# A graph network on one Trainium2 core: order of stores, weight parts and absent rows at the change of stages

**Profiler page.** How to read it: one execution, slowest core, us unless ns; L and a number is a source line. 1 busy time by engine, 2 the same in 40 slices (tenths; PEclk the granted TensorE clock), 3 DMA queues, 4 the chain that set the end, 5 groups by cost and what they waited for, 6 DMA issues and landing times.

```text
span 1133.1 us, 21237 instructions
## 1 busy us (share of the span) xinstructions
PE 1078.9 (95%) x5297; PEld 891.2 (79%) x5297; DVE 987.5 (87%) x2795; ACT 687.0 (61%) x1677; POOL 804.2 (71%) x840
## 2 busy tenths in 40 slices
PE   6999999999999999999889999999999999999996
PEld 4788777777777777777677888888888888888875
DVE  6999999999999999999977888888888888888865
ACT  3577777787777777667644455445544554554453
POOL 7777777777777777777677777777777777777610
PEclk9999999999999999999999999999999999999999
DMA  8557767767766656667877777777777777777620
GB/s 236 142 156 201 204 191 202 205 191 205 204 191 184 180 170 177 189 178 207 266 203 217 224 218 210 220 221 216 209 219 222 213 211 220 222 212 215 202 76 12
DMA packets 106088, 222.13 MB, mean 196 GB/s; under 512 B 20003, under 2 KB 57369, under 8 KB 106010
## 3 DMA queue, kind: packets, MB, share of 16 engines
q0 software_dynamic: 53408, 164.16, 50.9%
q1 hardware_dynamic: 52602, 57.11, 16.2%
HBM read 203.96 MB, written 17.23 MB: 195 GB/s over the span
## 4 chain that ended last, share of the span: by engine, by line
PE 63%; DVE 12%; POOL 10%; issue 9%; DMA 5%; ACT 1%; POOLq 0%; SPq 0%; DVEq 0%; ACTq 0%
PE ps_z L1405 27%; POOL raw L990 8%; PE ps_e L1128 7%; PE ps_s L1349 6%; PE ps_y L1405 6%; PE ps_sum L1133 4%; PE ps_sum L1135 4%; DVE msg L2182 4%; PE ps_tr L1474 3%; DVE oh L225 3%; DVE msg L2188 3%; DMA raw<-in_x,src_all 2%; PE ps_w L1228 2%; POOL grow L1051 1%; DMA grow<-table_dram,src_all 1%
## 5 line engine op out<-in xcount | busy, mean ns | idle before, releaser
L1051 POOL DMA_INDIRECT grow<-table_dram,src_all x401 | 390.1, 973 | 143.7 <-issue 118.3
L990 POOL DMA_INDIRECT raw<-in_x,src_all x399 | 379.6, 951 | 121.7 <-issue 102.8
L1405 PE MATMUL ps_z<-w_high,a 128*128 128x512 f32 x784 | 252.4, 393 | 0.5 <-DVE a L2545 0.5
L1128 PE MATMUL ps_e<-we,attr 65*128 65x256 f32 x832 | 225.1, 392 | 15.0 <-DVE msg L2188 12.5
L1133 PE MATMUL ps_sum<-msg,oh 128*128 128x512 f32 x464 | 227.3, 490 | 7.6 <-DVE msg L2188 7.1
L1677 ACT ACTIVATE msg<-raw,w_sb 128x256 fp32r<-128x256 f32 x416 | 193.1, 499 | 54.7 <-DMA raw<-in_x,src_all 47.4
L225 DVE TENSOR_SCALAR oh<-lane,rel 128x128 fp32r<-128x128 f32 x871 | 211.1, 302 | 17.3 <-DMA raw<-in_x,src_all 17.3
L1128 PEld LDWEIGHTS ps_e<-we,attr 65*128 65x128 f32 x832 | 152.5, 193 | 58.2 <-issue 34.7
L2182 DVE SCALAR_TENSOR_TENSOR msg<-raw,w_sb,msg 128x256 fp32r<-128x256 f32 x416 | 181.9, 474 | 8.3 <-ACT msg L1680 8.2
L1135 PE MATMUL ps_sum<-msg,oh 128*128 128x512 f32 x464 | 183.7, 396 | 0.0
L1908 ACT ACTIVATE aF<-ps_tr,be,g 128x128 f32<-128x128 f32 x392 | 149.9, 464 | 36.3 <-PE ps_tr L1474 34.2
(11 more groups left out here) (189 smaller groups left out, 1557.4 us busy)
## 6 DMA issues: line engine op xcount, KB each, us to landing
attr<-in_attrT SPq DMA_DIRECT2D x50, 192.0 KB, 3.9
raw<-in_x,src_all POOLq DMA_INDIRECT x416, 3.3
grow<-table_dram,src_all POOLq DMA_INDIRECT x401, 3.7
w_raw<-in_m_w SPq DMA_DIRECT2D x48, 128.0 KB
table_dram<-table SPq DMA_DIRECT2D x23, 256.0 KB, 2.9
attr<-in_attrT SPq DMA_DIRECT2D x24, 160.0 KB, 4.2
xs<-in_x SPq DMA_DIRECT2D x24, 128.0 KB
xTb<-in_xT SPq DMA_DIRECT2D x24, 128.0 KB, 2.6
```

What stands on the lines that cost most here:

```text
L990: pool.indirect_dma_start(out=raw[:, j, :], out_offset=None, in_=x, in_offset=bass.IndirectOffsetOnAxis(ap=src_all[:, q * TILES + j:q * TI ...
L1051: pool.indirect_dma_start(out=grow[:, j, :].bitcast(F32), out_offset=None, in_=table_dram, in_offset=bass.IndirectOffsetOnAxis(ap=src_all[ ...
L1128: mm = pe.matmul(ps_e[k % 3][:, (j - j0) * D:(j - j0 + 1) * D], attr[:, j * P:(j + 1) * P], we1[:, :], start=True, stop=True)
L1405: mm = pe.matmul(acc, left[a], right[b], start=False, stop=stop and a == 1, skip_group_check=True)
```

**Starting point.**

| what | value |
|---|---|
| time, median of 3 runs | 1137.17 us (1134.03 to 1137.71) |
| the profiled execution | 1134.93 us, its span 1133.1 us |
| PE busy | 1078.9 us (95%) |
| DVE busy | 987.5 us (87%) |
| POOL busy | 804.2 us (71%) |
| ACT busy | 687.0 us (61%) |
| chain that ended last | PE 63%, DVE 12%, POOL 10%, issue 9%, DMA 5%, ACT 1% |

**Computes.**

```python
# layer 0: neighbours weighted, two dense products, leaky relu, row norm
neighbor_emb = segment_sum(edge_val[:, None] * emb[edge_src], edge_dst)
out = emb @ W1.T + b1 + (neighbor_emb + neighbor_emb * emb) @ W2.T + b2
out = where(out >= 0, out, 0.2 * out); out = out / max(norm(out), 1e-12)
x1 = layernorm(x + out)
# layer 1: neighbours plus an edge network, then three dense layers
e = relu(ea @ ee_w1 + ee_b1) @ ee_w2 + ee_b2          # also a self loop with ea = 0
h = (1 + eps) * x1 + segment_sum(x1[src] + e, dst)
h = relu(ln(h @ w1 + b1, g1, be1))
h = relu(ln(h @ w2 + b2, g2, be2))
out = relu(ln(x1 + h @ w3 + b3, bn_g, bn_b))
result = layernorm(x1 + out)
```

**Modification.** It does three things, all in the stretch between the stages. (1) SyncE issues the stores of table and x1 of block 23 straight after those of block 22, ahead of block 22's `hb`, and with `put_table`, which waits only for the table to be made, in place of `store_table`, which first waits for all table and x1 stores in front to land. (2) TensorE does `add_absent(1)`, four matmuls, before the transposes of the first block rather than after the second set of gathered tiles. (3) VectorE makes the low parts of w3 (`direct_lows`, two operations) before it takes the second h (`take_h(1, ...)`) rather than after; they count on a semaphore of their own, and TensorE's third layer waits for that one.

```diff
@@ semaphores @@
+            w3_lows = m2("w3_lows")
...
-            HALVES = LAYER_2 + 2
@@ SyncE, end of the first stage @@
                 store_table(BLOCKS - 3, 0)
+                put_table(BLOCKS - 2, 1)
                 store_hb(BLOCKS - 3, 0)
-                store_table(BLOCKS - 2, 1)
                 put_table(BLOCKS - 1, 0)
                 load_bias(1)
@@ TensorE, first_block @@
                     for c in path.ahead[0:2]:
                         near_step(path, 1, c)
+                    add_absent(1)
                     turn_z(path, 0, 0, 0)
...
                     copy_highs(11, FIRST_HALVES)
-                    add_absent(1)
                     sums(path, 1, 1, 2)
@@ TensorE, late_iteration @@
                     if i == 1:
-                        pe.wait_ge(w_ready, HALVES)
+                        pe.wait_ge(w3_lows, N_SPLIT - KD - KH)
@@ VectorE, direct_lows @@
-                        dve.tensor_tensor(low_part, whole, high_part.bitcast(F32), ALU.subtract).then_inc(w_ready, 1)
+                        dve.tensor_tensor(low_part, whole, high_part.bitcast(F32), ALU.subtract).then_inc(w3_lows, 1)
@@ VectorE, first_block @@
                     make_window_lanes()
+                    direct_lows(KD + KH, N_SPLIT)
                     take_h(1, 2 * SUMS, 1)
                     weight_lows_from_copies(FIRST_HALVES + 5, LAYER_2)
-                    direct_lows(KD + KH, N_SPLIT)
                     dve.wait_ge(norms_in, 32)
```

**Effect.** About level: a run takes 0.22% less time than it did.

| | before | after |
|---|---|---|
| median | 1135.53 us (1133.0 to 1139.25, 22 runs) | 1133.63 us (1130.92 to 1134.97, 22 runs) |
| ratio | | 0.9978, 95% interval 0.9969 to 0.9986 |
| profiled execution, span | 1133.1 us | 1131.9 us |

The change makes the kernel 0.22% faster. A ratio of 1 lies outside the interval, and the lower end of the interval passes 0.3%. The medians stand 1.9 us apart; their own ratio is 0.9983.

What follows compares the result with a forecast made beforehand. Between the stages first the stores, then VectorE, then TensorE set the pace. Gains of 0 to 0.3 us from stores, 0 from absent rows and 1.5 from lows, about 1.6 us, led to 1135.3 us, within 1132.0 to 1138.2.

Steps and rivals of the forecast that it cites:

- The gap and the place of the lows: Before the second h: w3's low parts (2.39 us) fit VectorE's 3.68 us idle gap; TensorE's 1.47 us wait goes, worth 1.5.
- The stores keep nothing up to the second h: Between the stages: gathers start 1.3 us sooner, but TensorE waits for VectorE's low parts; second h stays at 569.8.
- The stores in all, 0 to 0.3 us: Between the stages: block 24's table store and the gathers start some 1.3 us sooner; 0 to 0.3 us is kept.
- The absent rows, 0: Four absent matmuls moved into TensorE's idle time make it ready as early as the gathers; 0 us gained.
- The strongest way to a slower end: Block 23's stores share DMA queues, block 24's land later, gathers meet TensorE worse over the loop; slower by over 0.3%: 0.05.

**Why the prediction was right, and where its shares were wrong.**

The prediction gave 1135.3 us within 1132.0 to 1138.2, a gain of about 1.6 us, and no change beyond 0.3% as likeliest. Measured were 1133.63 us and a ratio of 0.9978 (0.9969 to 0.9986), 1.9 us between the medians. Of the 1.7 us between forecast and measured time, 1.4 lie in the value it started from: the forecast took the three first executions of the kernel before (median 1137.17 us) and allowed 0.3 us for their lying high, and over 22 executions that kernel has 1135.53.

**The main cause.** VectorE made the last two low parts of w3 (the lows, 2.39 us) between the second h and the layer statistics that TensorE waited for. Made ahead of that h, in 3.68 us of idle time, they cost nothing, and TensorE's wait of 1.47 us ahead of the first transposes of normalized rows is gone. In every profile with this part in, the way from the second h to the third layer is 15.28 to 15.45 us; in every one without it 16.90 to 17.05 us. With the lows put back behind the second h and the rest of the change in, the wait was there again (1.40 us) and the kernel took 1137.34 us, beside 1135.79 for the kernel before (ratio 1.0005, 0.9992 to 1.0017). To keep all of the gain, the earlier stores are needed, which bring the gathers forward.

**The gap and the place of the lows: right.** The prediction said that the two low parts fit in VectorE's 3.68 us of idle time ahead of the second h, that the layer statistics would come early enough for about 1.8 us, and that TensorE would keep 1.5. The low parts took 2.36 us, 1.25 us of idle time is left, and TensorE gained 1.75 between the second h and the third layer (17.05 to 15.30). Most of the difference to the wait of 1.47 is overlap: before, the transposes started 1.48 us behind the modelled end of the five matmuls ahead of them, and now they start 0.13 us ahead of it, so 1.61 us go and not only the wait that the trace prints.

**The stores keep nothing up to the second h: right.** The prediction said that VectorE's low parts, and not the gathers, hold TensorE on the way to the second h. The early stores started the gathers 1.4 us sooner against the first h (5.82 to 4.38 us behind it). TensorE then waited 0.53 us for a low part of VectorE at 562.61 us, and no longer for a gathered tile (0.30 us at 560.25 before). With only the lows early the second h comes 23.03 us after the first, with the stores as well 23.08 us.

**The stores in all, 0 to 0.3 us: wrong.** This step asked only what the 1.3 us that the stores come forward are worth up to the second h, and let the rest pass with the words that the gathers shouldn't take the gain back. They would have taken more than half of it back if the stores had not moved. With the lows alone TensorE came earlier to four matmuls on gathered rows behind the third layer and waited 0.83 us for a tile; the way from the third layer to position 2's transposes was 10.99 us, and 9.83 us with the stores early too. Of a gain of 2.1 us with both, only 0.9 is kept to the end with the lows alone. With the stores alone the first h and the third layer were 40.13 us apart (40.41 before), and 0.3 us is also what two profiles differ by between first and second h where their kernels have the same instructions. So the 1.2 us belong to neither part by itself. GpSimd starts a gather every 1.25 us, and its tiles landed just ahead of TensorE's need: a TensorE moved alone meets the gathers, and gathers moved alone wait for a TensorE that is held by the low parts as before. The timed executions, compared at equal granted clock, agree: 1.0 us less than before with the lows alone (plus or minus 0.8), 2.3 with lows and stores (0.6), 0.7 with the stores alone (0.6), all estimates from a fit of span against clock.

**Where luck came in.** The prediction gave 1.5 of its 1.6 us to the lows by themselves, and by themselves they keep 0.9. Its sum came near the 2.1 us because the change also moved the stores, to which it gave next to nothing.

**The absent rows, 0: right as far as one profile of each tells.** With TensorE's four matmuls for the absent rows back in their old place the way from the first h to the third layer was 38.36 us, with them early 38.39.

**The strongest way to a slower end: did not happen.** The prediction feared that block 23's stores, put beside block 22's, would make block 24's land later, and that the shifted gathers would meet TensorE worse over the loop. From the start of block 24's table store to the first gather that waits for it there were 4.96 to 5.94 us in the five profiles with early stores and 5.37 to 6.13 in the three without, so no delay is seen, and the gathers started 0.7 to 1.7 us sooner against the first h than before. The loop took 22.40 us a block in all eight. The Trainium skill, "DMA: Bandwidth & Descriptors", under "Two DMAs through the same engine are not ordered", says that what stands on one queue of a DMA engine starts in order but that the order of landing is not promised, and that the completion semaphore is the order a kernel has. By that page a removed wait must leave a later one that counts all stores. It is so here: the gathers of position 1 proper wait for all 25 table stores, and x1 is read after all 25 of its stores. Whether they land out of order is not shown by any run here.

**The profiled execution gained less, and why.** Its span fell by 1.2 us only, though TensorE was 2.8 us earlier at the third layer, 0.76 of that from the first stage. Between 610 and 613 us TensorE's clock was granted at 0.53, and matmuls took 0.41 to 0.42 us that take 0.28 elsewhere; 1.5 us went there.

**What stays open.** The shares of the parts rest on one to three profiles each; the timed ratios (0.9987 for the lows alone, 0.9989 for the stores alone, 0.9986 for both) have intervals of about 0.12% to either side and can't tell them apart, and the comparison at equal clock can't exclude that the stores alone win up to 1.3 us. The 0.3 us by which the one profile of the kernel before is longer between first and second h arise ahead of the first instruction that the lows alone move, so they are no gain of the lows; why two executions differ there is not known. And TensorE waits for gathered tiles once more ahead of the next third layer, 1.61 us in three waits before and 1.23 with lows and stores early (absent rows in their old place): the change leaves most of that.

**What to carry to other kernels.**

Work that one engine does late but could do in a gap earlier is worth what the next engine stops waiting, not what the work takes: 2.36 us moved gave 1.75. When one chain is moved forward, look for the next place where it meets another, here the gathers at one in 1.25 us, and move that one too; here the two parts were worth 2.1 us together, and the first of them alone 0.9. For gains of 0.1% compare distances between two fixed places in the trace, and look at the granted clock of each distance first: one dip (0.9 to 1.5 us) is nearly as large as the gain.

**What the runs showed of the hardware.**

TensorE's granted clock fell for about 3 us at a time during the change of stages, in some executions and not in others: of the eight profiles five hold such dips between 540 and 620 us, eight dips in all, and three hold none. In the kernel after (window in us; busy time of each engine; then the granted clock, the DMA share and GB/s):

```profile
610.00:613.00 3.00, 3.00 (x17) 3.00 (x16) 1.71 (x5) 0.79 (x3) 2.39 (x3) 0.53 0.72 199
```

TensorE was busy throughout, and had waited 0.39, 0.78 and 0.43 us at 607.05, 608.34 and 609.67 us. The kernel before had waited 0.32, 0.97 and 0.32 us at the same three places, with no dip. The kernel with stores and lows early was profiled twice, and the same windows of both read, first

```profile
546.00:552.00 6.00, 5.18 (x22) 3.72 (x23) 5.64 (x14) 5.30 (x7) 2.79 (x3) 1.00 1.00 332
552.00:558.00 6.00, 4.00 (x20) 2.56 (x19) 5.50 (x16) 4.52 (x10) 4.47 (x6) 1.00 0.92 318
558.00:564.00 6.00, 5.62 (x25) 4.22 (x24) 5.93 (x17) 4.39 (x9) 4.48 (x6) 1.00 0.75 225
```

and then

```profile
546.00:552.00 6.00, 4.85 (x14) 3.27 (x15) 4.90 (x10) 4.62 (x8) 2.75 (x4) 0.72 1.00 342
552.00:558.00 6.00, 4.60 (x23) 3.30 (x21) 5.12 (x13) 3.71 (x6) 4.54 (x5) 1.00 0.94 326
558.00:564.00 6.00, 5.69 (x18) 4.17 (x18) 5.31 (x17) 5.17 (x13) 3.89 (x4) 0.72 0.78 231
```

A mean of 0.72 over 6 us is a bit over half of the window at 1.2 GHz and the rest at 2.4. Windows of 1 us inside the dips read 0.50. The two dips made the way from first to second h 24.80 us instead of 23.08. As the program is the same, its instructions alone don't decide whether a dip comes. Whether the change makes them rarer or more frequent is not shown. The Trainium skill, "TensorE: Matmul & The Clock Gate", under "What's actually happening", ties the clock to how busy TensorE has been of late, with two levels. The trace agrees on the two levels; on the tie, all eight dips begin shortly behind waits of TensorE (the longest of each 0.42 to 1.59 us), but waits of the same size stood in other executions without one.
